# A graph layer's message kernel: transposes of the products become fp32 products with the output's first layer

**Trace summary.** One profiled execution on the slowest core, in us unless ns is written; L12 is line 12 of the kernel. 1 busy time (PEld: TensorE's weight loads), 2 busy tenths in 40 slices (PEclk: granted clock), 3 DMA queues, 4 the chain that ended last, 5 costly groups with the idle time before them and its releaser, 6 DMA issues.

```text
span 5209.2 us, 90023 instructions
## 1 busy us (share of the span) xinstructions
PE 3874.5 (74%) x18788; PEld 2532.0 (49%) x19070; DVE 3843.4 (74%) x13416; ACT 2174.8 (42%) x7302; POOL 3056.6 (59%) x3173
## 2 busy tenths in 40 slices
PE   6666667777777777777777777877777887877778
PEld 2333334444444444444444455555545555554557
DVE  7667667777777777777777777787777777777777
ACT  4566444444444434444343434344343343333343
POOL 4556666655566565655566555666665555555563
PEclk8788888889888898988889989898898899988899
DMA  6455445545544444444444444454445555554547
GB/s 184 118 143 154 126 123 147 146 146 147 145 137 126 126 125 125 135 128 126 126 128 127 138 141 147 143 160 134 135 134 144 154 154 150 157 157 138 140 138 208
DMA packets 459534, 736.87 MB, mean 141 GB/s; under 512 B 87168, under 2 KB 255466, under 8 KB 459104
## 3 DMA queue, kind: packets, MB, share of 16 engines
q1 hardware_dynamic: 291606, 461.44, 34.0%
q0 software_dynamic: 100000, 206.60, 11.8%
q10 hardware_dynamic: 67626, 65.48, 3.8%
HBM read 465.36 MB, written 267.82 MB: 141 GB/s over the span
## 4 chain that ended last, share of the span: by engine, by line
another core or an unknown queue 30%; PE 28%; DVE 15%; issue 13%; ACT 11%; ACTq 2%; DMA 1%; SPq 0%; DVEq 0%; POOL 0%; POOLq 0%
PE p_m L1225 6%; PE p_w L1219 6%; PE p_z L1214 5%; ACT msg L725 5%; PE p_h L1234 5%; PE p_seg L1264 4%; DVE hg L1004 4%; ACT hg L719 3%; DVE product L1012 3%; DVE act L981 2%; DVE onehot L990 2%; DVE seg_hot L1038 2%; ACTq L688 1%; ACT gelu L709 1%
## 5 line engine op out<-in xcount | busy, mean ns | idle before, releaser
L590 POOL DMA_INDIRECT sorted_rows<-msg,row_idx x3125 | 3015.7, 965 | 2074.5 <-issue 968.0
L725 ACT ACTIVATE msg<-p_m,weight 128x128 f32<-128x128 f32 x3136 | 896.2, 369 | 1891.2 <-remote 1322.9
L1012 DVE CUSTOM_DVE_ANT_0 product<-onehot,p_pos,start_at 128x112 bf16<-128x112 bf16 x3136 | 852.6, 327 | 789.7 <-remote 760.5
L1225 PE MATMUL p_m<-ident,hg 128*128 128x128 f32 x3136 | 584.4, 316 | 1092.6 <-DVE hg L1004 917.4
L1264 PEld LDWEIGHTS p_seg<-seg_hot,seg 128*128 128x128 f32 x8288 | 1059.3, 195 | 442.1 <-issue 441.1
L1264 PE MATMUL p_seg<-seg_hot,seg 128*128 128x112 f32 x8288 | 1063.2, 277 | 99.3 <-issue 78.9
L1225 PEld LDWEIGHTS p_m<-ident,hg 128*128 128x128 f32 x3136 | 395.4, 159 | 1315.7 <-DVE hg L1004 811.9
L1219 PE MATMUL p_w<-act,w_f 128*128 128x512 f32 x1568 | 955.0, 695 | 5.0 <-DVE act L981 4.2
L1214 PE MATMUL p_z<-attr,w_f 128*128 128x512 f32 x1568 | 890.1, 652 | 69.9 <-DMA attr<-in_attrT 33.8
L1004 DVE SCALAR_TENSOR_TENSOR hg<-p_w,bias_w,hg 128x512 f32<-128x512 f32 x784 | 587.2, 749 | 279.4 <-ACT hg L719 140.1
L709 ACT ACTIVATE gelu<-p_z 128x512 f32<-128x512 f32 x784 | 471.9, 602 | 639.5 <-PE p_z L1214 383.9
(11 more groups left out here) (116 smaller groups left out, 2117.5 us busy)
## 6 DMA issues: line engine op xcount, KB each, us to landing
seg<-sorted_rows SPq DMA_DIRECT2D x448, 322.5 KB
seg<-sorted_rows SPq DMA_DIRECT2D x196, 516.0 KB
ends<-ends SPq DMA_DIRECT2D x392, 256.0 KB
sorted_rows<-msg,row_idx POOLq DMA_INDIRECT x3125
sorted_rows<-zero_rows ACTq DMA_DIRECT2D x336, 129.0 KB
win<-h SPq DMA_DIRECT2D x392, 96.0 KB
attr<-in_attrT SPq DMA_DIRECT2D x392, 80.0 KB
seg<-sorted_rows SPq DMA_DIRECT2D x56, 387.0 KB
```

Of the source, the lines that this page charges most:

```text
L590: pool.indirect_dma_start(out=sorted_rows[:, :], out_offset=bass.IndirectOffsetOnAxis(ap=row_idx[:, slot, k:k + 1], axis=0), in_=msg[:, sl ...
L725: last = act.activation(msg[:, slot, k, 0:F], p_m[:, k, :], ACT.Copy, scale=weight[:, bass.ds(n.value(TILES_U, k), 1)])
L1012: last = dve.tensor_tensor_reduce(out=product[:, k, :], in0=onehot[:, slot, k, :], in1=p_pos[:, 0:BUCKETS], scale=1.0, scalar=start_at[:, ...
L1225: last = pe.transpose(p_m[:, k, :], hg[:, v, k, :], ident[:, :])
```

**Starting point.**

| | before |
|---|---|
| median of 3 runs | 5206.55 us (5201.86 to 5214.59) |
| the profiled execution | 5211.04 us, span 5209.2 us |
| mean granted clock of TensorE | 0.887 |
| busy: TensorE, VectorE, GpSimd, ScalarE | 74%, 74%, 59%, 42% |
| chain that ended last | unknown queue 30%, TensorE 28%, VectorE 15%, issue 13%, ScalarE 11% |
| the transposes (L1225) on that chain | 6% |

**Task.**

```python
h = relu(layernorm(x)) @ W_in2f.T
W = smu(f_ij @ W_f1.T + b_f1) @ W_f2.T + b_f2
W = W * rcut_ij[:, None]
x_ij = h[idx_j] * W
agg = segment_sum(x_ij, idx_i, num_segments=n_nodes)     # idx_i = src, idx_j = dst
out = x + smu(agg @ W_o1.T + b_o1) @ W_o2.T + b_o2
# smu(x) = ((1 + a) x + (1 - a) x erf(mu (1 - a) x)) / 2,  a = 0.01, mu = 2.5
```

**Modification.** The turn of a unit is a product with an identity matrix. After the change it is an ordinary fp32 product of each tile of `hg` with `w_o1`: it turns the tile and applies the output's first layer to each edge, ahead of weight and sum, which is linear. So `agg` holds the first layer's output, `hidden` is gone in the main program, and ScalarE's activations read `agg` directly. The sum of the two activations goes from VectorE to GpSimd (`add_parts`), where the bias of `x_out` is added three groups ahead. `x_out` holds 14 groups and not 7, and all 14 are loaded ahead of the tail, one every two steps from the last round but one on; six index tiles give up their place in SBUF to it. `w_o1` is loaded earlier, with a semaphore of its own.

```diff
-DEEP = 7
+DEEP = 14
-LOADS_EVERY = 4
+LOADS_EVERY = 2
+BIAS_AHEAD = 3
...
+            sp.dma_start(w_o1[:, :], t["w_o1T"]).then_inc(s_w_o1, 16)
             load_x(2)
...
+            def add_parts(g):
+                b = g % 2
+                pool.wait_ge(s_oe, g + 1)
+                if g > 1:
+                    pool.wait_ge(s_om, g - 1)
+                pool.tensor_tensor(hid[:, b, :], hid_gelu[:, b, :], hid_lin[:, b, :], ALU.add).then_inc(s_os, 1)
+
             beats(pool, step, tail=False)
+            for g in range(BIAS_AHEAD):
+                add_bias(g, 0)
             for g in range(n_groups):
-                add_bias(g, 0)
+                add_parts(g)
+                if g + BIAS_AHEAD < n_groups:
+                    add_bias(g + BIAS_AHEAD, 0)
...
             def hidden_out(g, turn):
                 b, n = g % 2, turn * n_groups + g
-                act.wait_ge(s_u, n + 1)
+                if turn == 0:
+                    act.wait_ge(s_agg, first_sum[rounds - 1] + g + 1)
+                    inner = agg[:, g * NODE_G:(g + 1) * NODE_G, :].rearrange("p l n -> p (l n)")
+                else:
+                    act.wait_ge(s_u, g + 1)
+                    inner = p_u[b][:, :, :].rearrange("p a n -> p (a n)")[:, 0:GROUP]
                 if n > 1:
                     act.wait_ge(s_os, n - 1)
-                inner = p_u[b][:, :, :].rearrange("p a n -> p (a n)")[:, 0:GROUP]
...
-                if st.group(3) is not None:
-                    smu_out(st.group(3), 0)
...
                 for k in range(TILES_U):
-                    last = pe.transpose(p_m[:, k, :], hg[:, v, k, :], ident[:, :])
+                    last = pe.matmul(p_m[:, k, :], hg[:, v, k, :], w_o1[:, :], start=True, stop=True)
                 last.then_inc(s_turn, 1)
...
-                if st.group(2) is not None:
-                    hidden(st.group(2), 0)
```

More of the change, by code:

```diff
@@ L182, in build @@
         reach = sb("reach", [1, 6])
[L183 to L188, removed]
         counts = sb("counts", [1, rounds + 1, BUCKETS])
@@ L220, in build @@
         seg_hot = sb("seg_hot", [LANES, SEGS, SLOT_T, NODE_P])
+        with ExitStack() as numbers_only:
+            src_i = sb("src_i", [LANES, r_tiles], I32, numbers_only)
+            quot = sb("quot", [LANES, r_tiles], I32, numbers_only)
+            same_l = sb("same_l", [LANES, 2, CHUNK], F32, numbers_only)
+            dst_i = sb("dst_i", [CHUNK, UNIT], I32, numbers_only)
+            dst_u = sb("dst_u", [CHUNK, UNIT], U16, numbers_only)
+            dst_off = sb("dst_off", [CHUNK, UNIT], F32, numbers_only)
         x_out = sb("x_out", [NODE_P, DEEP, NODE_G, F])
@@ L248, in build @@
         s_attr_ones = sem("s_attr_ones")
-        s_w_in, s_w_f1, s_w_f2 = sem("s_w_in"), sem("s_w_f1"), sem("s_w_f2")
+        s_w_in, s_w_f1, s_w_f2, s_w_o1 = sem("s_w_in"), sem("s_w_f1"), sem("s_w_f2"), sem("s_w_o1")
         s_scaled_out = sem("s_scaled_out")
@@ L293, in build @@
         s_out = [sem(f"s_out{b}") for b in range(DEEP)]
-        N_LD = 5
+        N_LD = 4
         x_rows = t["x"][0:full_lanes * rows_l, :].rearrange("(p n) f -> p n f", n=rows_l)
@@ L465, in _ @@
             load_ends(Count(1), 1)
+            sp.dma_start(w_o1[:, :], t["w_o1T"]).then_inc(s_w_o1, 16)
             load_x(2)
-            for dst, src in ((w_o1[:, :], t["w_o1T"]), (w_o2[:, :], t["w_o2T"]),
+            for dst, src in ((w_o2[:, :], t["w_o2T"]),
                              (bias_o1[:, :], t["biases"][0, 1, :].unsqueeze(1)),
@@ L1136, in check, with smu_out @@
                 dve.tensor_scalar(general[:, :], reach[:, 5:6], most + 0.5, None, ALU.is_gt).then_inc(s_flag, 1)
-            def smu_out(g, turn):
-                b, n = g % 2, turn * n_groups + g
+            def smu_out(g):
+                b, n = g % 2, n_groups + g
                 dve.wait_ge(s_oe, n + 1)
@@ L1177, in everywhere @@
                     if g < n_groups:
-                        smu_out(g, 1)
+                        smu_out(g)
                     if g >= 1:
@@ L1266, in bucket_sum, with hidden @@
                 last.then_inc(s_seg, 1)
[L1268 to L1273, removed]
+            def hidden(g):
+                b, n = g % 2, n_groups + g
+                pe.wait_ge(s_oe, n - 1)
                 pe.matmul(p_u[b][:, :, :].rearrange("p a n -> p (a n)")[:, 0:GROUP], w_o1[:, :],
@@ L1304, in step @@
                     bucket_sum(it)
+                if st.rnd == 0 and st.i is None and st.c == 2:
+                    pe.wait_ge(s_w_o1, 16)
                 if st.has(2):
@@ L1356, in everywhere @@
                     if g < n_groups:
-                        hidden(g, 1)
+                        hidden(g)
                     if g >= 1:
```

**Forecast.** The prediction took GpSimd's runs of scatters to pace the body and TensorE to bound the tail. It summed 5206.5 + 5 (unhidden body work) - 20 (tail saving) to about 5191 us, and forecast 5189 us, range 5165 to 5300 us.

**Effect.** Run time went up by 2.4%.

| | before | after |
|---|---|---|
| median | 5207.69 us (10 runs) | 5332.08 us (9 runs) |
| ratio | | 1.0236, 95% interval 1.0215 to 1.0256 |
| span of the profiled execution | 5209.2 us | 5338.9 us |
| first to last turn of a unit | 28.7 to 5093.4 us | 30.5 to 5238.2 us |
| from the last turn to the end | 115.8 us | 100.7 us |

The change made the kernel 2.4% slower. The rows of the turn split the 129.7 us between the two profiled spans: 1.8 us ahead of the first turn, 143.0 us in the body (5207.7 against 5064.7 us), and 15.1 us given back in the tail.

What follows compares the result with a forecast made beforehand.

Steps and rivals of the forecast that it cites:

- The price of the products: Body: four transposes at 0.44 us become four fp32 products at 0.87 us, 0.43 us more TensorE work per unit, 337 us in all.
- I expect most of it to hide: Body: most of the 337 us of added TensorE work hides behind GpSimd's scatters; 5 us left for what does not.
- one break of about 2.7 us: Body: weighting and scatters resume together about 2 us after GpSimd's run of scatters ends; that run paces the units, not TensorE.
- TensorE's 917 us of idle time: Body, ahead of the transposes: TensorE sat idle 917 us for VectorE's product, taken as a sign that it does not pace.
- The other side: Body: transposes stand on the chain for about 0.4 us of nearly every unit; half of 337 us shows, about 5355 us; slower 0.35.
- The tail: Tail: 28 groups each save 0.77 us, 21.5 us, if TensorE's 2.64 us bounds; counted as 20 us after GpSimd and loads.
- GpSimd and the loads would take some of the gain: Tail: some of the 21.5 us is lost to GpSimd and the loads, so 20 us counted with the shorter end.
- the prediction's own sum of 5191 us: Whole kernel: 5206.5 + 5 - 20, about 5191 us, beside a stated forecast of 5189 us.

**Why the prediction was wrong: the products did not hide behind the scatters.**

**The price of the products was near at full clock, and too low where it counted.** The prediction gave each unit 0.43 us more TensorE work, 337 us in all, from four transposes at 0.44 us and four fp32 products at 0.87 us. Where the granted clock was full, the turn took a median 0.66 us before and 1.16 us after, 0.50 us more, and over the whole run its busy time rose by 433 us (584.4 to 1017.2 us). In the breaks that decide, those in which GpSimd's next scatters waited for a filter product that TensorE had still to make, the granted clock was mostly at 0.50, the lower of its two levels (1.2 GHz): through the whole turn in 139 of 175 such breaks before and 123 of 189 after. In one such break before and one after, TensorE had idled for 4.76 and 2.25 us, the granted clock fell within that idle time, and the four products took 2.07 us where the transposes took 1.11 us: 0.96 us more. The Trainium skill (TensorE: Matmul & The Clock Gate, section "What's actually happening") says that the low clock is the default state and that activity releases the throttle. The trace agrees: behind the idle time the granted clock was 0.50 through both turns, and after the turn and the filter product it was full again.

**The step that failed: "I expect most of it to hide", with 5 us left for what does not.** The body lost 143 us. This is the main cause of the measured outcome: the four fp32 products of a unit, nearly twice as long as the transposes, stand in TensorE's order between VectorE's product of filter and row and the next product of the second filter layer, and GpSimd's next scatters wait for that filter product's signal. In the breaks between runs of scatters where that filter product was still to come, GpSimd lost 489 us after and 344 us before; the other breaks stayed at 857 and 861 us. With nothing but the transposes of the kernel before made fp32 products, the ratio was 1.027; with nothing but the transposes put back into the kernel after, 0.9972. These two runs show that the products are the cause; that they cost by way of this wait is read from the breaks, and moving the turn bore it out only in part.

**Where the reading went astray.** Two things were taken as slack. First, the scatters do pace the body, as the prediction said (their busy time is 3016 and 3020 us), but the breaks between their runs were read from one break of about 2.7 us, as if each followed the run by itself. Of the 553 breaks before, 179 ended only behind a filter product that was still to come at the end of the run. Second, TensorE's 917 us of idle time ahead of the transposes was read as room for longer ones. It is a wait at the head of a path: once VectorE's product is there, turn, rank, selection of rows and filter product follow in order, and GpSimd waits at the end. An engine that idles before a step says nothing on whether someone waits behind it.

**The other side was named rightly in part, and its price came near by luck.** The prediction's rival said that the transposes stand on the chain of nearly every unit, so that the idle time is no slack and half of the 337 us shows, about 5355 us. No slack it was, and the body lost 143 us, 42% of the 337 us. But it lost them in about a quarter of the units, at a higher price each: 194 breaks of this kind in 784 units.

**The tail was nearly right.** Forecast 20 us of saving, measured 15.1 us: the first groups fell to TensorE's 2.65 us (forecast 2.64 us), and later ones took about 3.1 us. GpSimd's own work is 1.27 us for the bias and 1.14 us for the addition it took over, 2.41 us, so less than TensorE's. What it lacked was x: from the fifteenth group on, the first not loaded ahead, its bias waited for the load of `x_out` (11 times in all, 13.5 us, at most 4.4 us), and the addition behind it waited too. That GpSimd and the loads would take some of the gain was said; they took more. The forecast of 5189 us also lies 2 us under the prediction's own sum of 5191 us, with no reason given; it plays no part in the miss.

**What stays open.** With the turn moved behind the filter product and ScalarE's copy of the selected rows moved ahead of its weighting of the turned rows, the kernel after took 1.0015 of the unmoved kernel before, and the kernel before took 0.9860, so a ratio of 1.0157 between them remained of 1.0236. The weighted rows were then the last thing that the scatters waited for in 87 breaks of the kernel after against 20 of the kernel before, which fits the turn delaying the weighting; no run separated that from plain load on TensorE, which was busy 81% of the time in that kernel after. No run took GpSimd's wait for the filter product out either, which would test the path itself.

**What to carry to other kernels.**

Before work is counted as hidden behind a pacing engine, look at each kind of break in that engine's run and at what ended last there; a break that ends with the engine that gets the work can lengthen by nearly all of the added work, at the clock that engine has just then (here a median 0.77 us longer, for turns that ended 0.96 us later). Idle time in front of a step is slack only if nobody waits at the end of the chain behind it. Where a longer step must stay, its place in the program order is worth trying: two moves of order made the kernel after 2.2% faster (1.0236 to 1.0015) and the kernel before 1.4% faster.

**What the runs showed of the hardware.**

TensorE's signals reached the other engines late and in bunches, behind GpSimd's runs of scatters. In the timeline before:

```profile
2500.59 0.66 PE L1225 MATMUL p_m<-ident,hg 128*128 128x128 f32 x4 [0.45 <-issue]
...
2504.18 0.96 POOL L590 DMA_INDIRECT sorted_rows<-msg,row_idx  x1 [0.30 <-issue]
...
2507.04 1.14 ACT L725 ACTIVATE msg<-p_m,weight 128x128 f32<-128x128 f32 x4 [7.27 <-remote]
```

The turn ended at 2501.25 us, and the trace's record of its semaphore has the update at 2506.92 us, in one bunch, within 0.35 us, with six other signals of TensorE; the run of scatters had ended at 2505.14 us. That is what "remote" stands for in this wait of ScalarE. The trace before has 341 such bunches of three or more signals within 0.35 us, at least one of them over 1.5 us late; none came while a scatter was in progress, and all but one came within 2.2 us of the end of one. No run took the scatters away, so that they hold the signals is what the times suggest, not something shown.
